# One gather of forty replaced by 128 one-row transfers from two other queues, in a graph message-passing kernel on one NeuronCore

## The chip, the cores and the metric

The kernel runs on one core of a Trainium2 chip, on the core's five engines: TensorE (PE), VectorE (DVE), ScalarE (ACT), GpSimd (POOL) and SyncE (SP), and on its 16 DMA engines. The metric is the device time of one execution in microseconds (us); lower is better.

## The reference

There are 12,500 nodes with 64 features and 212,500 edges with 64 features, sorted by destination. What matters of the reference:

```python
h = jnp.maximum(_layernorm(x, axis=-1), 0.0)
msg_in = jnp.concatenate([h[src], edge_x], axis=1)          # 212500 x 128
msg = jax.nn.relu(msg_in @ W_pre + b_pre)
z_sum = jax.ops.segment_sum(msg, dst, num_segments=num)
deg = jax.ops.segment_sum(jnp.ones(dst.shape, msg.dtype), dst, num_segments=num)
z = z_sum / jnp.maximum(deg, 1.0)[:, None]
out = jax.nn.relu(z @ W_up + b_up) + h
x = x + jnp.where(deg[:, None] > 0, out, h)
```

## The kernel before

The edges are cut into 415 chunks of 512 (CHUNK = J * P, J = 4 edges on each of 128 partitions), five chunks to a step (U = 5), 83 steps, and a tail of 20 edges. First h is computed and stored in DRAM as h_table, while the first ten chunks are worked on with raw rows of x. From chunk 15 (FIRST) on there is a loop of 40 bodies (BODIES); a body is two steps, ten chunks, one for each of the ten buffers comb[0..9] (RING).

Each engine runs its own copy of this loop, and semaphores order them:

- GpSimd, gather(): for each chunk four indirect DMAs, each of which fetches 128 rows of h_table (256 bytes each) by the indices in src_idx. So forty gathers a body. Before a chunk it waits until the chunk ten earlier, whose buffer it fills, has been turned.
- Sync: load_next_idx loads the indices of one step (src_idx has two buffers) once the gathers that read the buffer's old indices have landed; then five times load_next_edges, the edge features of a chunk; then store_result and load_next_part, results and inputs of the node update. This twice a body. Edge loads of a body are for the chunks 10i+15 to 10i+24.
- TensorE: turn(n) waits for edge_in and h_in of the buffer and transposes the chunk into PSUM, then multiply(n - 1) with W_pre, then sum_window(n - 2), a product with a one-hot of the destinations. Twice a body project().
- ScalarE: chunk(n) copies the transposed chunk out of PSUM (line 448); twice a body stage().
- VectorE: one-hots, bias and relu, the addition of the window's sums (its position is read into a register, line 753), and the node update.

Halfway through the loop TensorE and VectorE leave it once for a check on the indices, and go on with a second loop over the other bodies (MIDDLE).

At the end of the kernel a flag is read into a register on every engine (lines 329, 394, 482, 598, 870), and a general path is skipped.

Of the kernel before, what the change touches and what calls it, by code (L numbers as in the profile page):

```python
# [5 lines left out]
def gnn_kernel(nc, x, src, dst, edge, W_pre, b_pre, W_up, b_up, out):  # L6
    f32, i32 = mybir.dt.float32, mybir.dt.int32
# [29 lines left out]
    PAIRS = RAW // 2  # L37


    NK = N // P  # L40
    MAIN = NK * P
    REST = N - MAIN
# [29 lines left out]

    dst_steps = dst[0:TAIL0].rearrange("(i e) -> i e", i=STEPS)
    DROWS = STEPS // 16 * 16
    src_steps = src[0:TAIL0].rearrange("(i u p j) -> i p u j", i=STEPS, u=U, p=P)
    edge_chunks = edge[0:TAIL0, :].rearrange("(c p j) f -> c p j f", p=P, j=J)
    x_main = x[0:MAIN, :].rearrange("(p k) f -> p k f", k=NK)
# [4 lines left out]
    with ExitStack() as ctx:  # L82
        def sb(name, shape, dt=f32):
            return ctx.enter_context(nc.sbuf_tensor(name, shape, dt))
# [39 lines left out]

        comb = [sb(f"comb{k}", [P, J, F]) for k in range(RING)]
        src_idx = [sb(f"src_idx{k}", [P, U, J], i32) for k in range(2)]
        onehot = [sb(f"onehot{k}", [P, J, WIN]) for k in range(U)]
        comb_t = [sb(f"comb_t{k}", [F, J, P]) for k in range(2)]
        msg = [sb(f"msg{k}", [P, J, F]) for k in range(2)]
# [50 lines left out]

        edge_in = [sem(f"edge_in{k}") for k in range(RING)]
        h_in = [sem(f"h_in{k}") for k in range(RING)]
        idx_loads_begun, gathers_begun = sem("idx_loads_begun"), sem("gathers_begun")
        turned, evacuated, multiplied = sem("turned"), sem("evacuated"), sem("multiplied")
        msg_ready, onehot_ready, summed, added = sem("msg_ready"), sem("onehot_ready"), sem("summed"), sem("added")
# [21 lines left out]

        def after_loop(e):
            return LOOP_FIN * FIN + e * 2 * NP

        block = ctx.enter_context(nc.Block())

        @block.sync
        def _(sp):
# [73 lines left out]
            def load_more():  # L288
                sp.wait_ge(h_stored, 16 * (len(PIECES) + 1))
                for e in range(EXTRA):  # L290
                    sp.dma_start(more_x[e][:, :, :], nodes_of(x, after_loop(e), NP)).then_inc(more_in, 16)
                    sp.dma_start(more_h[e][:, :, :], nodes_of(h_table, after_loop(e), NP)).then_inc(more_in, 16)

            for i in range(2):
                load_next_idx(LAG + 2 * i, 1, i + 1)
                for u in range(U):
                    load_next_edges(FIRST + RING * i + u, U + u)
                if i == 0:
                    load_more()
                else:  # L300
                    load_part(2 * i - 1, 1)
                load_next_idx(LAG + 2 * i + 1, 0, i + 2)
                for u in range(U):
                    load_next_edges(FIRST + RING * i + U + u, u)
                if i == 0:
                    load_part(0, 0)
                else:
                    store_result(0, 0)
                    load_next_part(2, 0)
            with sp.Fori(2, BODIES) as i:  # L310
                load_next_idx(2 * i + LAG, 1, i + 1)
                for u in range(U):
                    load_next_edges(RING * i + (FIRST + u), U + u)
                store_result(2 * i - 3, 1)
                load_next_part(2 * i - 1, 1)
                load_next_idx(2 * i + (LAG + 1), 0, i + 2)
                for u in range(U):
                    load_next_edges(RING * i + (FIRST + U + u), u)
                store_result(2 * i - 2, 0)
                load_next_part(2 * i, 0)  # L320
            load_next_part(LOOP_FIN - 1, 1)
# [27 lines left out]
        @block.gpsimd  # L349
        def _(pool):  # L350
            pool.memset(ident[:, :], 0.0).then_inc(pool_prep, 1)
            pool.wait_ge(pool_prep, 1)
            pool.affine_select(out=ident[:, :], in_=ident[:, :], compare_op=ALU.not_equal, fill=1.0,
                               base=0, pattern=[[-1, P]], channel_multiplier=1).then_inc(consts_made, 1)
            pool.iota(iota[:, 0:WIN], pattern=[[1, WIN]], base=0, channel_multiplier=0,
                      allow_small_or_imprecise_dtypes=True).then_inc(consts_made, 1)

            pool.iota(base_min[:, :], pattern=[[FIN, STEPS]], base=-(LAG - 1) * FIN, channel_multiplier=0
                      ).then_inc(consts_made, 1)

            def gather(k, table, index):
                pool.sem_inc(gathers_begun, 1)  # L362
                for j in range(J):
                    pool.indirect_dma_start(  # L364
                        out=comb[k][:, j, 0:D], out_offset=None, in_=table[:, :],
                        in_offset=bass.IndirectOffsetOnAxis(ap=index[:, j:j + 1], axis=0),
                        bounds_check=None).then_inc(h_in[k], 16)

            for n in range(RAW):
                if n % U == 0:  # L370
                    pool.wait_ge(idx_in[n // U], 16)
                gather(n, x, src_idx[n // U][:, n % U, :])
            pool.wait_ge(h_stored, 16 * (len(PIECES) + 1))
            pool.wait_ge(idx_in[0], 32)
            for n in range(RAW, FIRST):
                pool.wait_ge(turned, n - (RING - 1))
                gather(n % RING, h_table, src_idx[0][:, n % U, :])
            with pool.Fori(0, BODIES) as i:  # L378
                pool.wait_ge(idx_in[1], 16 * i + 32)
                for u in range(U):  # L380
                    pool.wait_ge(turned, RING * i + (FIRST + u - (RING - 1)))  # L381
                    gather(U + u, h_table, src_idx[1][:, u, :])
                pool.wait_ge(idx_in[0], 16 * i + 48)
                for u in range(U):
                    pool.wait_ge(turned, RING * i + (FIRST + U + u - (RING - 1)))  # L385
                    gather(u, h_table, src_idx[0][:, u, :])
            pool.wait_ge(tail_in, 16 * 4)
            pool.indirect_dma_start(
                out=tail_comb[:, 0:D], out_offset=None, in_=h_table[:, :],
                in_offset=bass.IndirectOffsetOnAxis(ap=tail_src[:, 0:1], axis=0),  # L390
                bounds_check=None).then_inc(tail_h_in, 16)

            pool.wait_ge(flag_ready, 1)
            flag = pool.value_load(n_outside[0:1, 0:1], min_val=0, max_val=FLAG_MAX)
            with pool.If(flag > 0):
                pool.wait_ge(onehot_ready, CHUNKS)
                pool.iota(iota[:, :], pattern=[[1, GN]], base=0, channel_multiplier=0,
                          allow_small_or_imprecise_dtypes=True).then_inc(iota_wide, 1)
                with pool.Fori(0, GT) as t:
                    pool.wait_ge(g_in, 48 * t + 48)  # L400
                    pool.sem_inc(gathers_begun, 1)
                    pool.indirect_dma_start(
                        out=comb[0][0:GE, 0, 0:D], out_offset=None, in_=h_table[:, :],
                        in_offset=bass.IndirectOffsetOnAxis(ap=g_src[:, 0:1], axis=0),
                        bounds_check=None).then_inc(g_h_in, 16)
            with pool.Else():
                pool.nop()

        @block.scalar
        def _(act):  # L410
# [51 lines left out]
                        act.wait_ge(base_turned, 1)  # L462
                    clear(*ZEROINGS[n - ZERO0])
            act.wait_ge(acc_zero, 2 + len(ZEROINGS))
            with act.Fori(0, BODIES) as i:
                for u in range(RING):
                    chunk(RING * i + (FIRST + u), FIRST + u)
                    if u % U == 2:

                        act.wait_ge(added, RING * i + (FIRST + u - 2))  # L470
                        act.wait_ge(deg_added, RING * i + (FIRST + u - 2))
                        stage((2 * i + u // U) * FIN, HALF)
            act.wait_ge(turned, DONE)
            act.activation(comb_t[CHUNKS % 2][:, 0, 0:TAIL], ps_t[CHUNKS % 2][:, 0:TAIL], ACT.Copy).then_inc(evacuated, 1)

# [19 lines left out]
        def _(pe):  # L495
# [11 lines left out]
                                        dst_f[:, u * CHUNK + j:(u + 1) * CHUNK:J], ident[0:STEPS, 0:STEPS])  # L507
                last.then_inc(rel_turned, 1)

            def turn(n, k, uses):  # L510
                pe.wait_ge(edge_in[k], 16 * uses)
                pe.wait_ge(h_in[k], 16 * J * uses)
                for j in range(J):
                    last = pe.transpose(ps_t[k % 2][:, j * P:(j + 1) * P], comb[k][:, j, :], ident[:, :])  # L514
                last.then_inc(turned, 1)
# [42 lines left out]
            def body(i):  # L558
                for u in range(RING):
                    n, k = RING * i + (FIRST + u), FIRST + u  # L560

                    turn(n, k % RING, i + (2 if u < U else 3))
                    multiply(n - 1, k - 1)
                    sum_window(n - 2, k - 2)
                    if u % U == 3:
                        pe.wait_ge(staged, 2 * i + (u // U + 1))
                        project(HALF)

            with pe.Fori(0, MIDDLE) as i:
                body(i)  # L570
            pe.wait_ge(out_cols, 1)
            pe.matmul(ps_cnt[0:1, 0:2], ones[:, 0:1], outside[:, :], start=True, stop=False)
# [353 lines left out]
```

## Time and profile before

| | us |
|---|---|
| median of 3 runs (2115.56 to 2118.87) | 2117.6 |
| the profiled execution | 2117.23 |
| its span, first to last instruction | 2115.1 |
| GpSimd busy | 1587.6 (75%) |
| TensorE matmul busy | 1433.5 (68%) |
| VectorE busy | 970.1 (46%) |
| ScalarE busy | 324.2 (15%) |
| mean granted TensorE clock | 0.775 of full speed |

Busy time of an engine does not count register instructions, semaphores and the issue of DMAs; these stand in the profile under the engine's queue (SPq, ACTq and so on). Sync does nothing but such work, so it has no busy share. The 2.1 us between the span and the execution's time lie outside the first and last instruction.

### The profile page before, as it was taken

To read this page: it belongs to the slowest core of one execution; us is meant where nothing else is said; L and a number is where in the kernel's file an instruction comes from. 1 tells how busy PE (TensorE), PEld (TensorE's weight loads), DVE (VectorE), ACT (ScalarE), POOL (GpSimd) and SP (SyncE) were. 2 spreads that over 40 slices of the span, in tenths; PEclk is the share of its full clock that TensorE was granted. 3 is DMA by queue.
4 is the path that set the end of the run, shared out by engine and by line. 5 is a ranking of instruction groups with operands and counts; after the bars stand their busy time and mean duration, and the time that the engine had idled before them with its cause. 6 is when DMAs were issued, how large, how long until landed. Compare 5 with 4: busy or idle time off the path is not lost.

```text
span 2115.1 us, 33006 instructions
## 1 busy us (share of the span) xinstructions
PE 1433.5 (68%) x8994; PEld 1381.3 (65%) x8994; DVE 970.1 (46%) x2750; ACT 324.2 (15%) x587; POOL 1587.6 (75%) x1669
## 2 busy tenths in 40 slices
PE   1876666666767666776766767776666767676766
PEld 0866666666666666766656666676666667576666
DVE  6744444444444444444454444444444444444444
ACT  6411111111111111111111111111111111111111
POOL 7777777777777777777777777777777777777775
PEclk9877878787787777778677787777787787878777
DMA  6322333222222233322232223322222223332231
GB/s 174 86 56 56 60 63 59 56 56 55 56 56 56 56 58 63 60 56 56 56 56 56 56 56 60 64 58 55 56 56 56 56 56 57 62 61 56 56 58 22
DMA packets 370160, 127.05 MB, mean 60 GB/s; under 512 B 342210, under 2 KB 342476, under 8 KB 370060
## 3 DMA queue, kind: packets, MB, share of 16 engines
q1 hardware_dynamic: 316990, 72.34, 16.0%
q0 software_dynamic: 53152, 54.51, 14.6%
q8 instruction: 7, 0.11, 0.0%
q14 instruction: 11, 0.08, 0.0%
HBM read 120.30 MB, written 6.40 MB: 60 GB/s over the span
## 4 chain that ended last, share of the span: by engine, by line
POOL 70%; issue 24%; DVE 2%; POOLq 1%; PE 1%; ACT 1%; DMA 0%; DVEq 0%; SPq 0%; ACTq 0%
POOL comb L364 70%; ACT nodes L425 1%; DVE stats L637 1%; PE bank L520 1%; POOLq L362 0%; POOLq L385 0%; PE bank L530 0%; DMA nodes<-in_x_dram 0%; POOLq L378 0%; POOLq L381 0%; PE bank L514 0%; DMA comb<-h_table,src_idx 0%; DVE nodes L647 0%; DVE e_stats L637 0%; DVE acc L699 0%
## 5 line engine op out<-in xcount | busy, mean ns | idle before, releaser
L364 POOL DMA_INDIRECT comb<-h_table,src_idx x1620 | 1545.8, 954 | 495.4 <-issue 491.8
L514 PE MATMUL bank<-ident,comb 128*128 128x128 f32 x1660 | 340.9, 341 | 625.5 <-DMA comb<-h_table,src_idx 615.3
L749 DVE TENSOR_TENSOR msg<-bank,b_neg 128x512 f32<-128x512 f32 x415 | 286.9, 691 | 1000.2 <-PE bank L520 999.3
L514 PEld LDWEIGHTS bank<-ident,comb 128*128 128x128 f32 x1660 | 224.7, 172 | 674.2 <-issue 476.5
L520 PE MATMUL bank<-w_pre,comb_t 128*128 128x128 f32 x3320 | 635.3, 356 | 26.8 <-ACT comb_t L448 26.5
L520 PEld LDWEIGHTS bank<-w_pre,comb_t 128*128 128x128 f32 x3320 | 592.7, 267 | 28.7 <-issue 24.3
L530 PEld LDWEIGHTS bank<-onehot,msg 128*128 128x128 f32 x3320 | 563.3, 255 | 1.5 <-DVE msg L749 1.4
L530 PE MATMUL bank<-onehot,msg 128*128 128x64 f32 x3320 | 557.3, 327 | 1.0 <-DVE msg L749 1.0
L448 ACT ACTIVATE comb_t<-bank 128x512 f32<-128x512 f32 x415 | 247.6, 597 | 1743.4 <-PE bank L514 1743.3
L759 DVE TENSOR_REDUCE deg_win<-onehot 128x64 f32<-128x256 f32 x415 | 244.5, 589 | 58.2 <-issue 17.1
L742 DVE TENSOR_TENSOR onehot<-iota,rel_cols 128x256 f32<-128x256 f32 x415 | 176.4, 425 | 9.0 <-issue 8.9
L762 DVE TENSOR_TENSOR acc<-acc,bank 128x64 f32 x415 | 89.2, 215 | 35.7 <-PE bank L530 34.4
L764 DVE TENSOR_TENSOR acc<-acc,deg_win 128x64 f32 x415 | 94.2, 227 | 4.9 <-issue 0.3
L537 PE MATMUL bank<-w_up,sums 128*75 128x65 f32 x324 | 51.9, 252 | 2.7 <-ACT sums L453 2.7
L538 PE MATMUL bank<-b_last,sums 128*75 128x65 f32 x324 | 50.6, 247 | 0.0
L364 POOL DMA_INDIRECT comb<-in_x_dram,src_idx x40 | 39.9, 999 | 13.8 <-issue 11.9
L537 PEld LDWEIGHTS bank<-w_up,sums 128*75 128x75 f32 x324 | 40.7, 170 | 2.8 <-issue 2.8
L538 PEld LDWEIGHTS bank<-b_last,sums 128*75 128x75 f32 x324 | 39.4, 165 | 0.0
L453 ACT ACTIVATE sums<-acc 128x300 f32 (+1 forms) x81 | 36.4, 450 | 5.2 <-DVE acc L860 5.1
L774 DVE SCALAR_TENSOR_TENSOR upd<-bank,deg_inv 75x128 f32<-75x128 f32 (+1 forms) x82 | 23.5, 287 | 2.8
L778 DVE TENSOR_TENSOR res<-upd,xh 75x128 f32<-75x128 f32 x80 | 23.0, 287 | 2.8
L425 ACT ACTIVATE nodes<-nodes,shift,rstd 128x64 f32<-128x64 f32 x68 | 23.0, 426 | 3.3 <-DVE shift L667 3.3
(96 smaller groups left out, 151.3 us busy)
## 6 DMA issues: line engine op xcount, KB each, us to landing
comb<-in_edge_attr_dram SPq DMA_DIRECT2D x415, 128.0 KB, 2.8
comb<-h_table,src_idx POOLq DMA_INDIRECT x1620, 2.5
x_part<-in_x_dram SPq DMA_DIRECT2D x80, 37.5 KB
h_part<-h_table SPq DMA_DIRECT2D x80, 37.5 KB
out_dram<-res SPq DMA_DIRECT2D x80, 37.5 KB
nodes<-in_x_dram SPq DMA_DIRECT2D x3, 768.0 KB, 10.6
h_table<-nodes SPq DMA_DIRECT2D x3, 768.0 KB
src_idx<-in_src_dram SPq DMA_DIRECT2D x83, 10.0 KB
```

Of the source, the lines that this page charges most:

```text
L364: pool.indirect_dma_start(out=comb[k][:, j, 0:D], out_offset=None, in_=table[:, :], in_offset=bass.IndirectOffsetOnAxis(ap=index[:, j:j + ...
L448: act.activation(comb_t[k % 2][:, :, :], ps_t[k % 2][:, :].rearrange("p (j e) -> p j e", j=J), ACT.Copy).then_inc(evacuated, 1)
L514: last = pe.transpose(ps_t[k % 2][:, j * P:(j + 1) * P], comb[k][:, j, :], ident[:, :])
L520: last = pe.matmul(ps_m[k % 2][:, j * F:(j + 1) * F], comb_t[k % 2][:, j, :], w_pre[:, :], start=True, stop=True)
L530: last = pe.matmul(ps_w[k % 2][:, 0:WIN], msg[k % 2][:, j, :], onehot[k % U][:, j, :], start=(j == 0), stop=(j == J - 1))
L537: pe.matmul(o, sums[:, 0, q, 0:p], w_up[:, :], start=True, stop=False)
L538: last = pe.matmul(o, sums[:, 1, q, 0:p], b_last[:, :], start=False, stop=True)
L742: dve.tensor_tensor(onehot[k % U][:, :, :], iota[:, 0:WIN].unsqueeze(1).broadcast_to([P, J, WIN]), rel.unsqueeze(2).broadcast_to([P, J, WI ...
L749: dve.tensor_tensor(msg[k % 2][:, :, :], ps_m[k % 2][:, :].rearrange("p (j f) -> p j f", j=J), b_neg[:, :].unsqueeze(1).broadcast_to([P, J ...
L759: dve.tensor_reduce(deg_win[:, :], onehot[k % U][:, :, :].rearrange("p j w -> p w j"), AX.X, ALU.add).then_inc(deg_summed, 1)
L762: dve.tensor_tensor(z, z, ps_w[k % 2][:, 0:WIN], ALU.add).then_inc(added, 1)
L764: dve.tensor_tensor(deg, deg, deg_win[:, :], ALU.add).then_inc(deg_added, 1)
```

## The change

In bodies 1 to 39 the last of the four gathers of one chunk of ten (ROW_U = 2, so chunk 10i+17, buffer comb[7], column j = 3) is left out. Its 128 rows are fetched instead by 128 direct transfers of one row each: partitions 0 to 63 from Sync's queue and 64 to 127 from ScalarE's. For this Sync loads the 128 node numbers of that column into one partition (row_idx). Each of the two engines reads them into registers, eight at a time, and issues eight transfers whose DRAM address comes from the register; it does so eight times a body, after the work of chunks u = 2 to 9. Sync's rows of a body are those of the same body's chunk 17; ScalarE's are those of the next body's. TensorE's turn of that chunk waits for four more semaphores. Body 0 keeps all gathers, so it is taken out of GpSimd's and TensorE's loops, and ScalarE's last body, without rows, out of its loop.

```diff
+    ROW_U = 2
+    ROW_K = U + ROW_U
+    ROW_J = J - 1
+    ROW_HALF = P // 2
+    ROW_AT = range(2, 10)
+    ROW_CUTS = [q * ROW_HALF // len(ROW_AT) for q in range(len(ROW_AT) + 1)]
+    ROW_DONE = 16 * ROW_HALF // 2
...
+    src_tiles = src[0:TAIL0].rearrange("(c p j) -> c p j", p=P, j=J)
...
+        row_idx = sb("row_idx", [1, P], i32)
...
+        def fetch_rows(eng, kind, first, past, landed):
+            nodes_read = nc.values_load_multi_w_load_instructions(
+                row_idx[0:1, first:past], engines=[kind], min_val=0, max_val=N - 1,
+                skip_runtime_bounds_check_because="the sources are nodes")[1]
+            for p, node in zip(range(first, past), nodes_read):
+                eng.dma_start(comb[ROW_K][p:p + 1, ROW_J, 0:D], h_table[bass.ds(node, 1), :]).then_inc(landed, 16)
...
+            def load_row_idx(i):
+
+                if not isinstance(i, int) or i > 1:
+                    for h in range(2):
+                        sp.wait_ge(rows_by_act[h], ROW_DONE * (i - 1))
+                    sp.sem_inc(row_loads_begun, 1)
+                sp.dma_start(row_idx[:, :].unsqueeze(2), src_tiles[bass.ds(RING * i + (FIRST + ROW_U), 1), :, ROW_J:ROW_J + 1],
+                             allow_slow_non_contiguous=True).then_inc(row_idx_in, 16)
+
+            def load_body_edges(i, u, with_rows=True):
+                load_next_edges(RING * i + (FIRST + u), (U + u) % RING)
+                if with_rows and u in ROW_AT:
+                    q = u - ROW_AT[0]
+                    if q == 0:
+                        sp.wait_ge(row_idx_in, 16 * i)
+                        sp.sem_inc(row_loads_begun, 1)
+                    fetch_rows(sp, mybir.EngineType.SP, ROW_CUTS[q], ROW_CUTS[q + 1], rows_by_sp[q % 2])
...
             with sp.Fori(2, BODIES) as i:
                 load_next_idx(2 * i + LAG, 1, i + 1)
+                load_row_idx(i)
                 for u in range(U):
-                    load_next_edges(RING * i + (FIRST + u), U + u)
+                    load_body_edges(i, u)
                 store_result(2 * i - 3, 1)
                 load_next_part(2 * i - 1, 1)
                 load_next_idx(2 * i + (LAG + 1), 0, i + 2)
-                for u in range(U):
-                    load_next_edges(RING * i + (FIRST + U + u), u)
+                for u in range(U, RING):
+                    load_body_edges(i, u)
...
-            def gather(k, table, index):
+            def gather(k, table, index, tiles=J):
                 pool.sem_inc(gathers_begun, 1)
-                for j in range(J):
+                for j in range(tiles):
...
+                    gather(U + u, h_table, src_idx[1][:, u, :], ROW_J if row_tile and u == ROW_U else J)
...
+            gather_body(0, False)
+            with pool.Fori(1, BODIES) as i:
+                gather_body(i, True)
...
+            def body(i, with_rows):
                 for u in range(RING):
                     chunk(RING * i + (FIRST + u), FIRST + u)
+                    if with_rows and u in ROW_AT:
+                        q = u - ROW_AT[0]
+                        if q == 0:
+                            act.wait_ge(row_idx_in, 16 * i + 16)
+                            act.sem_inc(act_rows_begun, 1)
+                        fetch_rows(act, mybir.EngineType.Activation, ROW_HALF + ROW_CUTS[q], ROW_HALF + ROW_CUTS[q + 1],
+                                   rows_by_act[q % 2])
...
+            with act.Fori(0, BODIES - 1) as i:
+                body(i, True)
+            body(BODIES - 1, False)
...
+                    pe.wait_ge(h_in[k], 16 * (J - 1) * bodies + 16 * J * 2)
+                    for h in range(2):
+                        pe.wait_ge(rows_by_sp[h], ROW_DONE * bodies)
+                        pe.wait_ge(rows_by_act[h], ROW_DONE * bodies)
```

## Rows read from the trace of the kernel before

**Rows 1.** The page's chain that ended last, shares of the span.

```profile
POOL 70%; issue 24%; DVE 2%; POOLq 1%; PE 1%; ACT 1%; DMA 0%; DVEq 0%; SPq 0%; ACTq 0%
```

**Rows 2.** Timeline in the main loop: start us, duration us, [idle before].

```profile
1003.72 0.94 POOL L364 DMA_INDIRECT comb<-h_table,src_idx  x1 [0.30 <-issue]
1004.97 0.94 POOL L364 DMA_INDIRECT comb<-h_table,src_idx  x1 [0.30 <-issue]
```

**Rows 3.** Waits, whole span: us in total, times, longest us.

```profile
ACT comb_t L448 <- PE bank L514: 1743.3, 400, 11.6
...
PE bank L514 <- DMA comb<-h_table,src_idx: 615.3, 379, 3.5
POOL comb L364 <- issue: 503.7, 1653, 0.3
```

**Rows 4.** Busy time by stretch: the opening, and one body.

```profile
core 0: us, PE busy (x) PEld busy (x) DVE busy (x) ACT busy (x) POOL busy (x), PEclk, DMA share, GB/s
0.00:96.00 96.00, 45.79 (x326) 43.12 (x327) 73.07 (x320) 56.94 (x105) 70.16 (x79) 0.95 0.55 140
...
996.00:1046.00 50.00, 34.42 (x216) 33.12 (x216) 23.05 (x64) 6.66 (x12) 37.94 (x40) 0.76 0.30 56
```

**Rows 5.** Waits of Sync's own queue, 150 to 2050 us.

```profile
SPq L265 <- DMA comb<-h_table,src_idx: 1417.1, 76, 19.7
```

**Rows 6.** Timeline of Sync's queue, the last half body.

```profile
2047.84 0.40 SPq L216 DMA_DIRECT2D src_idx<-in_src_dram  x1
2048.49 3.70 SPq L220 DMA_DIRECT2D comb<-in_edge_attr_dram  x5
2052.39 0.47 SPq L286 DMA_DIRECT2D out_dram<-res  x1
2053.06 0.34 SPq L277 DMA_DIRECT2D x_part<-in_x_dram  x1
2053.49 0.38 SPq L278 DMA_DIRECT2D h_part<-h_table  x1
```

**Rows 7.** Sync's instructions by line: duration in ns, min/median/max.

```profile
L220 SPq DMA_DIRECT2D comb<-in_edge_attr_dram x415: 539/543/1722, 5.7 to 2051.7; - x139
L220 SPq FUSED_REGOPS  x380: 46/46/52, 160.6 to 2051.5; - x190
L220 SPq MOVE comb<-in_edge_attr_dram x380: 29/29/29, 160.6 to 2051.6; - x190
...
L242 SPq DMA_DIRECT2D base_row<-in_dst_dram x1: 293/293/293, 15.1 to 15.1; - x1
...
L277 SPq DMA_DIRECT2D x_part<-in_x_dram x80: 335/336/627, 91.8 to 2054.1; - x80
...
L278 SPq DMA_DIRECT2D h_part<-h_table x80: 330/375/550, 92.5 to 2054.5; - x80
```

**Rows 8.** Loads of one register by line: ns, min/median/max.

```profile
L329 SPq TENSOR_LOAD <-n_outside x1: 585/585/585, 2113.0 to 2113.0; - x1
...
L482 ACTq TENSOR_LOAD <-n_outside x1: 477/477/477, 2107.3 to 2107.3; - x1
...
L753 DVEq TENSOR_LOAD <-base_ok x415: 300/305/554, 58.4 to 2104.5; - x139
```

**Rows 9.** Timeline of ScalarE, then GpSimd, around the halfway check.

```profile
1104.80 0.60 ACT L448 ACTIVATE comb_t<-bank 128x512 f32<-128x512 f32 x1 [11.58 <-PE bank L514]
1108.46 0.60 ACT L448 ACTIVATE comb_t<-bank 128x512 f32<-128x512 f32 x1 [3.06 <-PE bank L514]
1110.56 0.60 ACT L448 ACTIVATE comb_t<-bank 128x512 f32<-128x512 f32 x1 [1.50 <-PE bank L514]
...
1113.10 0.60 ACT L448 ACTIVATE comb_t<-bank 128x512 f32<-128x512 f32 x1 [1.36 <-PE bank L514]
...
1103.11 0.94 POOL L364 DMA_INDIRECT comb<-h_table,src_idx  x1 [0.30 <-issue]
1104.36 0.94 POOL L364 DMA_INDIRECT comb<-h_table,src_idx  x1 [0.30 <-issue]
```

**Rows 10.** Timeline of Sync's queue, start of body 1.

```profile
109.54 0.39 SPq L216 DMA_DIRECT2D src_idx<-in_src_dram  x1
```

**Rows 11.** The page's instruction queues; gathers by line, landing in us min/median/max.

```profile
q8 instruction: 7, 0.11, 0.0%
q14 instruction: 11, 0.08, 0.0%
...
DMA to landing us min/median/max: 2.3/2.5/4.0
```

**Rows 12.** The last chunk's transposes on TensorE, and the span.

```profile
2098.41 0.64 PE L514 MATMUL bank<-ident,comb 128*128 128x128 f32 x4 [0.24 <-DMA comb<-h_table,src_idx]
...
core 0: 2115.1 us, clock 0.775
```

More of the change, by code:

```diff
@@ L37, in gnn_kernel @@
     PAIRS = RAW // 2
+    ROW_U = 2
[5 more added lines that the diff above has]
+    ROW_DONE = 16 * ROW_HALF // 2
+    assert all(sum(ROW_CUTS[q + 1] - ROW_CUTS[q] for q in range(h, len(ROW_AT), 2)) * 16 == ROW_DONE for h in range(2))
+    assert ROW_K == (FIRST + ROW_U) % RING and ROW_U <= ROW_AT[0]
     NK = N // P
@@ L182, in gnn_kernel @@
         h_in = [sem(f"h_in{k}") for k in range(RING)]
+        row_idx_in, row_loads_begun = sem("row_idx_in"), sem("row_loads_begun")
+        act_rows_begun = sem("act_rows_begun")
+        rows_by_sp, rows_by_act = ([sem(f"rows_by_{name}{h}") for h in range(2)] for name in ("sp", "act"))
         idx_loads_begun, gathers_begun = sem("idx_loads_begun"), sem("gathers_begun")
@@ L292, in load_more @@
                     sp.dma_start(more_h[e][:, :, :], nodes_of(h_table, after_loop(e), NP)).then_inc(more_in, 16)
+            def load_row_idx(i):
[13 more added lines that the diff above has]
+                    fetch_rows(sp, mybir.EngineType.SP, ROW_CUTS[q], ROW_CUTS[q + 1], rows_by_sp[q % 2])
             for i in range(2):
                 load_next_idx(LAG + 2 * i, 1, i + 1)
+                if i > 0:
+                    load_row_idx(i)
                 for u in range(U):
-                    load_next_edges(FIRST + RING * i + u, U + u)
+                    load_body_edges(i, u, i > 0)
                 if i == 0:
@@ L302, in _ @@
                 load_next_idx(LAG + 2 * i + 1, 0, i + 2)
-                for u in range(U):
-                    load_next_edges(FIRST + RING * i + U + u, u)
+                for u in range(U, RING):
+                    load_body_edges(i, u, i > 0)
                 if i == 0:
@@ L311, in _ @@
                 load_next_idx(2 * i + LAG, 1, i + 1)
+                load_row_idx(i)
                 for u in range(U):
-                    load_next_edges(RING * i + (FIRST + u), U + u)
+                    load_body_edges(i, u)
                 store_result(2 * i - 3, 1)
@@ L316, in _ @@
                 load_next_idx(2 * i + (LAG + 1), 0, i + 2)
-                for u in range(U):
-                    load_next_edges(RING * i + (FIRST + U + u), u)
+                for u in range(U, RING):
+                    load_body_edges(i, u)
                 store_result(2 * i - 2, 0)
@@ L377, in _, with gather_body @@
                 gather(n % RING, h_table, src_idx[0][:, n % U, :])
-            with pool.Fori(0, BODIES) as i:
+            def gather_body(i, row_tile):
                 pool.wait_ge(idx_in[1], 16 * i + 32)
@@ L381, in _ @@
                     pool.wait_ge(turned, RING * i + (FIRST + u - (RING - 1)))
-                    gather(U + u, h_table, src_idx[1][:, u, :])
+                    gather(U + u, h_table, src_idx[1][:, u, :], ROW_J if row_tile and u == ROW_U else J)
                 pool.wait_ge(idx_in[0], 16 * i + 48)
@@ L464, in _ @@
             act.wait_ge(acc_zero, 2 + len(ZEROINGS))
-            with act.Fori(0, BODIES) as i:
+            act.wait_ge(h_stored, 16 * (len(PIECES) + 1))
+            def body(i, with_rows):
                 for u in range(RING):
                     chunk(RING * i + (FIRST + u), FIRST + u)
+                    if with_rows and u in ROW_AT:
[5 more added lines that the diff above has]
+                                   rows_by_act[q % 2])
                     if u % U == 2:
@@ L508, in _, with turn @@
                 last.then_inc(rel_turned, 1)
-            def turn(n, k, uses):
+            def turn(n, k, uses, bodies=0):
                 pe.wait_ge(edge_in[k], 16 * uses)
-                pe.wait_ge(h_in[k], 16 * J * uses)
+                if isinstance(bodies, int) and bodies == 0:
+                    pe.wait_ge(h_in[k], 16 * J * uses)
+                else:
+                    pe.wait_ge(h_in[k], 16 * (J - 1) * bodies + 16 * J * 2)
+                    for h in range(2):
+                        pe.wait_ge(rows_by_sp[h], ROW_DONE * bodies)
+                        pe.wait_ge(rows_by_act[h], ROW_DONE * bodies)
                 for j in range(J):
@@ L560, in body @@
                     n, k = RING * i + (FIRST + u), FIRST + u
-                    turn(n, k % RING, i + (2 if u < U else 3))
+                    turn(n, k % RING, i + (2 if u < U else 3), i if u == ROW_U else 0)
                     multiply(n - 1, k - 1)
@@ L567, in body @@
                         project(HALF)
-            with pe.Fori(0, MIDDLE) as i:
+            body(0)
+            with pe.Fori(1, MIDDLE) as i:
                 body(i)
```

## Prediction

> **What bounds the kernel now.** I read the chain of waits first. It runs almost wholly through GpSimd's gathers: 70% of the span is inside them and 24% is "issue", the gap ahead of each [rows 1]. Then the timeline of GpSimd: in the main loop one gather begins 1.25 us after the one before, 0.94 us of work and 0.30 us of gap, without a break [rows 2]. 1660 gathers at 1.25 us are 2075 us of a 2115 us span. The reader is to see that nothing else sets the pace: in the list of waits GpSimd waits for "issue" alone, TensorE waits 615 us for gathers to land, and ScalarE 1743 us for TensorE [rows 3]. In a stretch of one body (50.0 us, ten chunks) ScalarE is busy 6.7 us, and TensorE 34 us at a granted clock of 0.76 [rows 4].
>
> The queue that is to take half the rows is Sync's. Between 150 and 2050 us it makes 76 waits, all in load_next_idx for gathers to land, 1417.1 us together, so 18.65 us of each half body of 25.0 us [rows 5]. It is therefore busy 6.35 us a half, **12.7 us a body**, and free 37.3 us. That is the room into which 64 rows must go. If it is not enough, Sync sets the pace, since GpSimd cannot begin a step before Sync has loaded the step's indices.
>
> **Removed.** In bodies 1 to 39 one gather of forty: 39 x 1.25 = 48.7 us of GpSimd's work, all of it on the path. Against the profiled execution's 2117.2 us (the runs' median, 2117.6, is the same within 0.02%) GpSimd alone would then give 2117.2 - 48.7 = **2068.5 us**, with a body of 48.75 us.
>
> **Added to Sync, per body.** (a) One row. Its transfer is a register sum for the address, a move and the DMA, as in the loop's other transfers at run-time addresses [rows 7]. The DMA's own time on the queue: 0.293 us for a static one-element load, 0.336 us for x_part, 0.375 us for h_part, which like the rows reads h_table [rows 7]. I take 0.336, the middle. Around it: the store of 2052.39 us ends at 2052.86 and x_part begins at 2053.06, after a register sum and a move, so 0.20 us; from x_part's end at 2053.40 to h_part at 2053.49, with the move alone, it is 0.09 us [rows 6]. Each row has a node of its own, so I take 0.20: a row costs 0.53 us (0.38 to 0.58), and 64 rows 34.0 us.
> (b) Node numbers into registers, eight per part. No row shows a load of several. One load on Sync takes 0.585 us, on ScalarE 0.477 us, on VectorE 0.305 us [rows 8]. With a gap as above, 0.65 us. The call asks for eight values at once, so I take one load per part, 8 x 0.65 = 5.2 us; the other end, one load per row, is 64 x 0.65 = 41.6 us.
> (c) load_row_idx and the semaphores: one DMA like src_idx's 0.40 us [rows 6], its register work, two waits on what ScalarE has fetched, two increments: 0.9 us.
> Together Sync's body is 12.7 + 34.0 + 5.2 + 0.9 = **52.8 us against GpSimd's 48.75**. It doesn't fit.
>
> The Trainium skill ("DMA: Bandwidth & Descriptors", Issuing engines are not separate DMA queues) says that issuing from several engines saves only the sequencer's time to start a DMA, usually small relative to the DMA. By that the rows would cost the queue about nothing and the time would be 2068.5 us; the trace does not agree, with 0.34 us on the queue for 37.5 KB and 0.29 us for four bytes.
>
> **Added to ScalarE.** 64 rows and 8 loads at its own 0.477 us, with ten copies whose sequencer part is short: 34 + 4.6 + about 3 = 42 us a body. It is under 48.75, so I cost it at nothing. What is queued behind a part is the next chunk's copy out of PSUM, at most one part (8 x 0.53 + 0.6 = 4.8 us) late, and TensorE's multiply behind that. If its rows were 0.1 us dearer it would reach 48. It also waits, after the copy of chunk 7 of a body, for the row numbers that Sync loads once chunk 9's gathers have landed, two chunks (10 us) later when Sync is on time and some 4 us when Sync runs late; the copy of chunk 8 and TensorE behind it wait too, which falls into the same slack as the next part.
>
> **Added to TensorE.** turn(17) of a body (and every chunk ten later) now waits for Sync's last row. Of the eight parts five stand in Sync's second half: 6.35 + 40 x 0.53 + 5 x 0.65 = 30.8 us after chunk 14's gathers have landed, while chunk 17's land 13.75 us after. So TensorE stands some 17 us once a body, with the multiply of chunk 16 behind it. I cost it at nothing: halfway through the run before, TensorE was held for 11.6 us, GpSimd's gathers went on at 1.25 us, and ScalarE's copies then came at 3.7, 2.1 and 2.5 us (8.3 us for three chunks) until it had caught up [rows 9]. GpSimd needs chunk 17's buffer only ten chunks later, some 45 us. The waits in load_next_edges want chunks turned that are nine back, which holds while the lag is about 17 us.
>
> **DMA engines.** 128 rows of 256 B are 32 KB, what the gather moved. The 16 engines are busy 0.30 of a body [rows 4], and edge loads keep their 0.543 us median issue in it [rows 7]; only in the opening, at 0.55, do issues stretch. I add nothing.
>
> **Sum.** Sync's chain begins with body 1, whose indices are issued at 109.54 us [rows 10]. From there Sync never waits, 39 bodies of B. After its last row: 2.5 us to land (as a gather) [rows 11], seven more chunks at 8.3 / 3 = 2.8 us, 19.4 us, and from the last chunk's transposes to the end as before, 2098.41 to 2115.1 = 16.7 us [rows 12]. The span is 109.5 + 39 B + 38.6, and the time outside the span 2.1 us: time = 150.2 + 39 B, if that is more than 2068.5. With B = 52.8 it is **2209 us**, 4.3% slower. The step at which it is no slower than before is B = 50.4; GpSimd is the bound below B = 49.2.
>
> **Rivals.**
> *The gathers stay the bound (faster).* It decides at B below 50.4, a row below 0.49 us. The one-element DMA gives 0.293 + 0.20 = 0.49: B = 50.2, 2108 us. If the row's address needs only the move, as h_part's does, a row is 0.336 + 0.09 = 0.43, B = 46 and the whole 48.7 us come: 2068.5. For it: both prices stand in the trace. Against: h_part shares its offset with x_part, and rows read h_table, where the DMA was dearest.
> *Sync's loop outgrows what its queue holds of the program (slower still).* A half body is some 35 instructions; 64 rows at three each and eight loads bring the body to about 280. At present the two instruction queues moved 18 packets in the whole run [rows 11], so no loop fetches itself anew. If this one does, each turn of it costs a transfer's way, 2.3 to 4.0 us by the gathers' landing [rows 11]: 39 x 2.5 = 98 us, 2307 us.
> The Trainium skill ("Runtime: NRT & Kernel Launch", Instruction fetch mechanics) speaks for it: most engines hold 512 instructions in two blocks of 256, and a taken branch to a block not held waits for its fetch. No row here shows such a stall.
> *One register load per row.* B = 12.7 + 34.0 + 41.6 + 0.9 = 89.2, 3629 us. The call's name and its eight-wide slice speak against.
> The same page's section gives about 200 ns per register even in bulk; eight would be 1.6 us and the time some 2520 us, an estimate from that page.
>
> **How the numbers follow.** A measurement of this kernel tells 0.2% from no change. Sync binds, its loop held: 0.52, 2121 to 2320 us, point 2209. Sync binds and fetches: 0.10, 2210 to 2420. One load per row: 0.03. So slower 0.65. Rows cheap enough: 0.30, 2068 to 2113. Between them, within 0.2%: 0.05. The prediction is 2209 us. Row prices of 0.38 to 0.58 us, and a part's load between one load's 0.65 us and twice its 0.585, give B from the floor to 12.7 + 37.1 + 9.4 + 0.9 = 60.1; I cut the top at B = 57.5, 2390 us, leaving out about 0.1 above, and reach down to the gathers' bound, 2066. The likeliest case alone is 2121 to 2320.
>
> **What would show each step.** Right: Sync's waits in load_next_idx all but vanish; GpSimd shows idle time released by the src_idx DMA, about 4 us a body; gathers still 1.25 us apart inside a step; x1581 of them from h_table; row DMAs on Sync at 0.53 us pitch and one load per part. A stall would show as more instruction packets and a gap at the loop's branch. Wrong: Sync still waits for gathers in each body and GpSimd has no gap (then a row cost under 0.47 us); or ScalarE's queue, not Sync's, is the one without waits; or the DMA on the queue is stretched to half a microsecond because two queues issue at once.

## The result and the profile after

The changed kernel takes 2068.39 us (median of 4 runs, 2066.92 to 2070.14) against 2118.23 us before: a ratio of 0.9767, interval 0.975 to 0.9784, 49.8 us faster. The forecast was 2209 us and slower. The time is the one that the first rival gave, 2068.5 us with the gathers as the bound, for a reason that it did not have. The profiled execution took 2070.14 us.

From the page: the chain that ended last, the gathers' group, and three queues (packets, MB, share).

```profile
SPq 67%; issue 21%; POOL 5%; DVE 2%; PE 2%; ACT 1%; DMA 1%; ACTq 1%; POOLq 0%; DVEq 0%
...
L409 POOL DMA_INDIRECT comb<-h_table,src_idx x1581 | 1509.1, 955 | 483.9 <-issue 475.0
...
q10 hardware_dynamic: 4992, 0.65, 0.2%
q8 instruction: 8, 0.13, 0.0%
q14 instruction: 16, 0.13, 0.0%
```

The chain has changed hands: before, GpSimd [rows 1]; now Sync's queue. Read alone, this says that the forecast's mechanism came true and Sync sets the pace. The next views contradict it. GpSimd's timeline in the main loop, then from the list of waits (us in total, times, longest) GpSimd's and TensorE's over the whole span, and Sync's between 120 and 2020 us:

```profile
1002.42 0.94 POOL L409 DMA_INDIRECT comb<-h_table,src_idx  x1 [0.30 <-issue]
1003.67 0.94 POOL L409 DMA_INDIRECT comb<-h_table,src_idx  x1 [0.30 <-issue]
```
```profile
POOL comb L409 <- issue: 486.8, 1596, 0.3
...
PE bank L583 <- DMA comb<-h_table: 289.3, 38, 12.1
```
```profile
SPq L289 <- DMA comb<-h_table,src_idx: 6.9, 2, 6.4
```

The gathers still come 1.25 us apart, as in [rows 2], and between 300 and 2000 us none waits over 0.3 us (over the whole span two wait for their indices, 3.9 us together; before, 4.0). At the same time Sync's wait for gathers has shrunk from 1417.1 us [rows 5] to 6.9 us: Sync has no room left. Both are true because the two are even. GpSimd's 39 gathers take 39 x (1509.1 + 483.9) / 1581 = 49.2 us a body. Sync's body is read from its timeline, from one load of row_idx to the next:

```profile
999.19 0.40 SPq L240 DMA_DIRECT2D src_idx<-in_src_dram  x1
999.98 0.62 SPq L324 DMA_DIRECT2D row_idx<-in_src_dram  x1
1000.86 2.18 SPq L244 DMA_DIRECT2D comb<-in_edge_attr_dram  x3
1004.23 3.31 SPq L233 DMA_DIRECT2D comb<-h_table  x8
1007.81 0.55 SPq L244 DMA_DIRECT2D comb<-in_edge_attr_dram  x1
1009.57 3.13 SPq L233 DMA_DIRECT2D comb<-h_table  x8
1012.96 0.55 SPq L244 DMA_DIRECT2D comb<-in_edge_attr_dram  x1
...
1048.25 0.40 SPq L240 DMA_DIRECT2D src_idx<-in_src_dram  x1
1049.04 0.61 SPq L324 DMA_DIRECT2D row_idx<-in_src_dram  x1
```

1049.04 - 999.98 = 49.1 us, where the forecast had 52.8. (The first two bodies with rows take 52.5 and 51.2 us, the other 36 on average 49.1, so the mean of all 38 is 49.25.) Within a part, eight rows take 3.13 us: (3.13 - 0.225) / 7 = 0.41 us a row, not 0.53. From the end of one edge load (1008.36) to the start of the next (1012.96) there are 4.6 us with a part between, against some 0.25 us without one [rows 6], so a part adds 4.35 us. The durations by line (ns, min/median/max) say which piece was wrong; they answer to [rows 7, 8]:

```profile
L233 ACTq DMA_DIRECT2D comb<-h_table x2496: 213/213/634, 113.7 to 2017.8; - x192
L233 SPq FUSED_REGOPS  x2496: 37/37/51, 114.6 to 2027.7; - x192
L233 SPq MOVE comb<-h_table x2496: 29/29/42, 114.7 to 2027.8; - x192
L233 SPq DMA_DIRECT2D comb<-h_table x2496: 219/225/311, 114.8 to 2027.8; - x192
```
```profile
L229 ACTq TENSOR_LOAD <-row_idx x312: 710/721/939, 112.8 to 2013.9; - x156
L229 SPq TENSOR_LOAD <-row_idx x312: 702/969/1021, 113.2 to 2023.8; - x156
```

Each row does have its register sum and its move, 0.41 - 0.225 = 0.19 us with their gaps, as forecast (0.20). It is the DMA that is short: 0.225 us, below every DMA that I had priced it by. The load of eight is dearer, 0.97 us for 0.585 of one.

### The profile page after: what moved, and what is told of

Its sections match the earlier page's. It is cut to its first block, busy times and chain, and to the rows that moved or that the text cites. A ratio compares the mean times of both kernels' runs of the same rounds, so it can differ in the third digit from the quotient of the medians.

```text
span 2068.3 us, 48986 instructions
## 1 busy us (share of the span) xinstructions
PE 1302.7 (63%) x8994; PEld 1233.5 (60%) x8994; DVE 961.3 (46%) x2750; ACT 319.7 (15%) x587; POOL 1550.9 (75%) x1630
## 4 chain that ended last, share of the span: by engine, by line
SPq 67%; issue 21%; POOL 5%; DVE 2%; PE 2%; ACT 1%; DMA 1%; ACTq 1%; POOLq 0%; DVEq 0%
SPq L233 34%; SPq L229 13%; SPq L244 11%; POOL comb L409 5%; SPq L240 2%; SPq L310 2%; SPq L301 2%; SPq L302 1%; SPq L324 1%; ACT nodes L474 1%; DVE stats L707 1%; PE bank L589 1%; SPq L293 1%; ACTq L233 0%; PE bank L599 0%
## 5 line engine op out<-in xcount | busy, mean ns | idle before, releaser
L409 POOL DMA_INDIRECT comb<-h_table,src_idx x1581 | 1509.1, 955 | 483.9 <-issue 475.0
L589 PE MATMUL bank<-w_pre,comb_t 128*128 128x128 f32 x3320 | 571.5, 327 | 282.7 <-ACT comb_t L497 280.2
L589 PEld LDWEIGHTS bank<-w_pre,comb_t 128*128 128x128 f32 x3320 | 512.0, 235 | 332.2 <-ACT comb_t L497 304.7
L599 PE MATMUL bank<-onehot,msg 128*128 128x64 f32 x3320 | 515.9, 310 | 0.6 <-DVE msg L819 0.6
L599 PEld LDWEIGHTS bank<-onehot,msg 128*128 128x128 f32 x3320 | 510.1, 234 | 1.4 <-DVE msg L819 1.3
L583 PE MATMUL bank<-ident,comb 128*128 128x128 f32 x1660 | 313.8, 323 | 305.3 <-DMA comb<-h_table 289.3
L497 ACT ACTIVATE comb_t<-bank 128x512 f32<-128x512 f32 x415 | 242.0, 593 | 1295.7 <-PE bank L583 790.5
L583 PEld LDWEIGHTS bank<-ident,comb 128*128 128x128 f32 x1660 | 242.4, 183 | 311.5 <-issue 302.2
L606 PE MATMUL bank<-w_up,sums 128*75 128x65 f32 x324 | 58.7, 274 | 151.0 <-ACT sums L502 151.0
L502 ACT ACTIVATE sums<-acc 128x300 f32 (+2 forms) x81 | 37.1, 458 | 408.6 <-DVE acc L834 243.2
```

The source lines that it names most:

```text
L409: pool.indirect_dma_start(out=comb[k][:, j, 0:D], out_offset=None, in_=table[:, :], in_offset=bass.IndirectOffsetOnAxis(ap=index[:, j:j + ...
L497: act.activation(comb_t[k % 2][:, :, :], ps_t[k % 2][:, :].rearrange("p (j e) -> p j e", j=J), ACT.Copy).then_inc(evacuated, 1)
L589: last = pe.matmul(ps_m[k % 2][:, j * F:(j + 1) * F], comb_t[k % 2][:, j, :], w_pre[:, :], start=True, stop=True)
L599: last = pe.matmul(ps_w[k % 2][:, 0:WIN], msg[k % 2][:, j, :], onehot[k % U][:, j, :], start=(j == 0), stop=(j == J - 1))
L606: pe.matmul(o, sums[:, 0, q, 0:p], w_up[:, :], start=True, stop=False)
```

## The experiments

Every ratio is to the kernel before on the same chip (medians 2114.3 to 2118.9 us). "By the formula" is the forecast's time = 150.2 + 39 B; B is Sync's body as the run's own trace shows it, (last - first row_idx load) / 38.

**1. Which of the two sets the pace: rows left out, or gathers put back.** First, the gather is left out and no row is fetched in its place. Second, all forty gathers stay and the rows go into a spare tile:

```
drop_only    -   if with_rows and u in ROW_AT:      +   if False:          (both queues; load_row_idx and turn's four waits out)
rows_extra   -   comb[ROW_K][p:p + 1, ROW_J, 0:D]   +   spare[p:p + 1, :]
             -   ROW_J if row_tile and u == ROW_U else J      +   J      (turn waits for all forty)
```

> The 39 gathers are left out and nothing is fetched in their place (that column of the buffer keeps old rows, so the result lacks 128 rows in each of 39 chunks). Theory G (the gathers are the bound, the rows are wholly covered): the same as the changed kernel, 2068 us within 4. Rival S (Sync's queue now sets the time, as the chain of waits of the changed kernel says with its 67%): without Sync's rows it is faster than the changed kernel, by 10 us or more.

> All forty gathers are kept and the rows are fetched as well, into a tile that nothing reads. Theory G: 2118 us as before the change, within 4, gathers 1.25 us apart, and Sync again waits about 1 us a body for gathers, since a body is 50.4 us and Sync's work 49.1. A rival in which the row transfers get in the way of the gathers (same DMA engines, same table) makes it slower than before by the price of the rows.

Without rows: 2063.38 us, ratio **0.9761** (0.9745 to 0.9777), not to be told from the change's 0.9767. With rows on top of forty gathers: 2119.32 us, **1.0024** (1.0013 to 1.0035). So the whole gain is the gather's, whatever the chain says: the 128 rows cost 0.24% on top of forty gathers, and nothing that can be told apart in place of the fortieth. Sync's waits for gathers, without rows (150 to 2020 us), then with rows and forty gathers (150 to 2050 us):

```profile
SPq L289 <- DMA comb<-h_table,src_idx: 1363.8, 76, 19.0
```
```profile
SPq L290 <- DMA comb<-h_table,src_idx: 49.4, 38, 2.0
```

The second is a gauge of Sync's own body: with forty gathers its body was 50.5 us, of which it waited 49.4 / 38 = 1.3 us, so 49.2 us are its work.

The Trainium skill ("DMA: Bandwidth & Descriptors", Issuing engines are not separate DMA queues) calls the time to start a DMA usually small beside the DMA. The time came out as that rule would have it, but not because of it: the rows and their loads filled some (1363.8 - 6.9) / 38 = 36 us of each Sync body.

**2. Is the room really used up: eight rows more, or fewer.** One more part of eight rows on Sync, into a spare tile; and 32 rows on Sync with 96 on ScalarE.

```
sp_plus8   +   if q in (1,):
           +       fetch_rows(sp, mybir.EngineType.SP, ROW_CUTS[q], ROW_CUTS[q + 1], more_rows, spare)
split32    -   ROW_HALF = P // 2      +   ROW_HALF = 32      (and ScalarE's cuts and counts to match)
```

> One part of eight rows more on Sync in each of 39 bodies, into a tile that nothing reads: 8 x 0.41 + 1.0 = 4.3 us. Theory G with the sum of the prediction (Sync full at 49.1 us): Sync becomes the bound, 150.2 + 39 x 53.4 = 2233 us, GpSimd waits for src_idx. Rival (Sync only looks full, its queue waits where the profile shows none): 2068 to 2090 us.

> 32 rows on Sync (eight parts of four) and 96 on ScalarE (eight parts of twelve). Sync's body falls by 32 x 0.41 = 13 us to about 35 us, ScalarE's queue rises by 32 x 0.37 = 12 us to about 45. Theory G: 2068 us within 4, and Sync waits some 13 us a body for gathers. Rival S: faster than the changed kernel. If ScalarE's chain of copies and parts is too long for the body, slower.

2344.41 us, **1.1089** (1.1071 to 1.1108), and 2328.01 us, **1.1008** (1.099 to 1.1027): both far slower than any sum of their rows. The instruction queue, which brings the engines their program, gives the reason (sp_plus8, split32). In the changed kernel it moved 16 packets, little more than before [rows 11]:

```profile
q14 instruction: 202, 1.65, 0.2%
```
```profile
q14 instruction: 206, 1.69, 0.2%
```

The 186 and 190 packets more are 4.9 for each turn of the loop: in both kernels one loop fetches its program anew each turn, which was the forecast's second rival. But Sync's loop, 275 instructions a turn counted in the trace and so four times the one of before (68), did not do it in the changed kernel, and with 300 it did. In split32 it is ScalarE's loop, of 336.

**3. What decides whether a loop is fetched anew: its size or its place.** Semaphore increments ahead of Sync's loop move it and change nothing in it:

```
pad32, pad64   +   for _ in range(32):        (64)
               +       sp.sem_inc(steps_past, 1)
               with sp.Fori(2, BODIES) as i:
plus8_pad32    the extra part of sp_plus8 with 32 increments
```

> The changed kernel with 32 semaphore increments that nobody waits for on Sync, once, ahead of its loop. They take a microsecond or two once. Theory F (a loop that reaches into a fourth block of 128 instructions is fetched anew at each turn; Sync's loop of 275 now lies in three, with borders before its 43rd and 171st instruction, and 32 more ahead of it put a third border before the 267th): Sync's body rises from 49.1 by about 3.1 us to 52.2, Sync becomes the bound, 150.2 + 39 x 52.2 = 2186 us, some five instruction packets more a body. Rival (what cost the extra part and the other split so much was time on the queue, not the place of the code): 2068 to 2072 us, instruction packets as before.

> The same with 64 increments: borders before the 107th and 235th instruction, three blocks. Theory F: 2068 us within 5, no packets more. Rival (the increments themselves, or the longer program, cost something): slower than the kernel with 32.

> One part of eight rows more on Sync, as before, with the 32 increments ahead of the loop: its 300 instructions then have borders before the 114th and 242nd, three blocks instead of four. Theory F with the sum of the prediction: Sync's body is 49.1 + 4.3 = 53.4 us, no stall, 2233 us; the run without the increments was 2344. Rival (place of the code means nothing): 2344 again.

With 32: 2196.74 us, **1.0374** (1.0356 to 1.0391). With 64: 2072.01 us, **0.9786** (0.977 to 0.9803). With the extra part and 32: 2228.68 us, **1.0518** (1.0501 to 1.0536), 116 us less than the same part without them. Sync's timeline at the loop's end and the instruction queue, with 32:

```profile
1053.44 0.37 SPq L303 DMA_DIRECT2D h_part<-h_table  x1
1056.84 0.42 SPq L241 DMA_DIRECT2D src_idx<-in_src_dram  x1
```
```profile
q14 instruction: 202, 1.65, 0.2%
```

The same two with 64:

```profile
1050.71 0.38 SPq L303 DMA_DIRECT2D h_part<-h_table  x1
1051.85 0.41 SPq L241 DMA_DIRECT2D src_idx<-in_src_dram  x1
```
```profile
q14 instruction: 17, 0.14, 0.0%
```

Over the branch the gap from h_part to src_idx is 3.0 us in place of 0.8. One packet is 1.65 MB / 202 = 8.2 KB. In Sync's stream a small gap (some 0.13 us) comes at every 128th instruction, and in ScalarE's too. Counted by these marks in the traces:

| loop | instructions | marks before its | blocks | packets in the run |
|---|---|---|---|---|
| the change, Sync | 275 | 43rd, 171st | 3 | 16 |
| pad64, Sync | 275 | 107th, 235th | 3 | 17 |
| plus8_pad32, Sync | 300 | 114th, 242nd | 3 | 17 |
| act_plus16 (below), ScalarE | 290 | 68th, 196th | 3 | 17 |
| pad32, Sync | 275 | 11th, 139th, 267th | 4 | 202 |
| sp_plus8, Sync | 300 | 18th, 146th, 274th | 4 | 202 |
| split32, ScalarE | 336 | 68th, 196th, 324th | 4 | 206 |

All fit: with two marks in it a loop is kept, with three it is fetched anew, which on Sync costs some 2.3 us at the branch and 0.3 us at each of the three marks. The change's own next mark would stand before its 299th instruction; by this count 24 instructions more ahead of the loop would bring it in (not run).

The Trainium skill ("Runtime: NRT & Kernel Launch", Instruction fetch mechanics) says 512 instructions in two blocks of 256 for most engines, with a stall where a branch leaves what is held. The stall is here. Whether the sizes are these, the places do not tell: if only every second mark were a border (pad32's 11th and 267th, sp_plus8's 18th and 274th, split32's 68th and 324th), the same three loops would lie in three blocks of 256, and the rest in two. The 4.9 packets a turn fit four blocks of 128, if a packet is one and one more is fetched beyond the loop's end, better than three of 256, which would be six packets; no run parts the two.

plus8_pad32 is also the forecast's mechanism without the fetch: B = (2141.4 - 111.0) / 38 = 53.4 us, by the formula 2234 us, measured 2228.68. GpSimd now waits for its indices, 145.6 us in the 32 bodies from 300 to 2000 us, 4.6 us a body:

```profile
POOL comb L416 <- DMA src_idx<-in_src_dram: 145.6, 59, 3.9
```

**4. What a row's DMA costs, and by what.** Sync's part as one transfer to eight partitions, with the node of its first row repeated; and 4 bytes a row in place of 256 on both queues (one run each).

```
eight_in_one   +   if kind == mybir.EngineType.SP:
               +       eng.dma_start(comb[ROW_K][first:past, ROW_J, 0:D],
               +                     h_table[bass.ds(nodes_read[0], 1), :].broadcast_to([past - first, D])
               ...
one_element    -   comb[ROW_K][p:p + 1, ROW_J, 0:D], h_table[bass.ds(node, 1), :]
               +   comb[ROW_K][p:p + 1, ROW_J, 0:1], h_table[bass.ds(node, 1), 0:1]
```

> Sync's part is one transfer of one row to eight partitions (a repeated source) instead of eight of one row each; ScalarE's as before. It leaves out 56 of Sync's 64 rows. For the price of a transfer on the queue: if it goes by the number of partitions or pieces, this one costs more than the single row's 0.225 us, towards x_part's 0.336 with 75 partitions. If every transfer costs the same and only the run's opening made the one-element load dear, it is 0.225 again. The time is the gathers' either way, 2068 us, with Sync waiting some 20 us a body.

> Each of the 128 transfers moves 4 bytes instead of 256 (it leaves out 63 of 64 features of these rows). For the price of a transfer on the queue: 0.225 us if the one-element load of the kernel before was dear (0.293) only because it stood in the opening; 0.29 if a one-element transfer is dearer than a row; less than 0.225 if the size counts. The time is the gathers', 2068 us.

2069.84 and 2069.78 us. The DMA on Sync's queue in each:

```profile
L233 SPq DMA_DIRECT2D comb<-h_table x312: 310/326/363, 113.6 to 2014.2; - x156
```
```profile
L233 SPq DMA_DIRECT2D comb<-h_table x2496: 219/225/311, 113.8 to 2027.8; - x192
```

Bytes don't matter here: 0.225 us for four as for 256. The shape does: 0.326 us for one row to eight partitions, close to the 0.336 of x_part [rows 7], the price that I gave to a row of one partition. That it is the number of partitions is not shown: the eight pieces and the repeated source came with it, and row_idx, 128 scattered numbers into one partition, takes 0.61 us (the timeline above). base_row's 0.293 us, also one element, was issued once, at 15.1 us; why it was dearer stays open. With Sync's rows cut to eight transfers a body the time is the same as with 64: again the gathers.

**5. Room on ScalarE, and other cuts.** Four parts of 16 rows on each queue; 48 rows on Sync and 80 on ScalarE; 16 rows more on ScalarE, into a spare tile.

```
parts16      -   ROW_AT = range(2, 10)      +   ROW_AT = range(2, 10, 2)
split48      -   ROW_HALF = P // 2          +   ROW_HALF = 48      (and ScalarE's cuts and counts to match)
act_plus16   +   if q in (1, 5): fetch_rows(act, ..., more_rows, spare)
```

> Four parts of 16 rows on each queue instead of eight of eight. Half the register loads: if a load of 16 takes about 1.4 us (0.585 for one, 0.969 for eight, 0.746 for four in the other split), Sync's body falls by 8 x 1.0 - 4 x 1.45 = 2.2 us to 46.9. Theory G (the gathers are the bound, Sync is only just under it): 2068 us within 4, and Sync waits some 2 us a body for gathers again. Rival S: faster. If the bursts on ScalarE (16 x 0.37 + 1.2 = 7.1 us, longer than a chunk) hold up TensorE beyond its slack: slower.

> 48 rows on Sync (eight parts of six), 80 on ScalarE (eight parts of ten). ScalarE's loop grows from 240 to 288 instructions and stays in three blocks of 128, so no fetch. Theory G: 2068 us within 4, Sync waits about 6 us a body. If ScalarE's chain (eight parts of 10 x 0.37 + 1.0 + 0.4 = 5.1 us, each ahead of the next copy) is already too long, slower, up to 2150.

> Two parts of eight rows more on ScalarE a body, into a tile that nothing reads: 2 x (8 x 0.37 + 1.0) = 8 us; its loop grows to about 290 instructions, three blocks. Theory G with ScalarE's sum of the prediction (42 us, under the gathers' 49): 2068 us within 4. Rival (ScalarE is as full as Sync): about 2118 + 39 x 8 - 48 less some slack, so over 2300.

parts16: 2067.14 us, **0.9775** (0.9759 to 0.9792), with Sync waiting for gathers again (65.0 us between 300 and 2000 us). act_plus16: 2072.31 us, **0.9807** (0.9791 to 0.9824). split48, with as many rows on ScalarE as act_plus16: 2237.01 us, **1.0585** (1.0567 to 1.0603), a miss, and no fetch (17 packets). Its chain, and its loads of row numbers:

```profile
ACTq 59%; issue 20%; PE 10%; ACT 7%; DVE 2%; POOL 1%; DMA 0%; DVEq 0%; SPq 0%; POOLq 0%
```
```profile
L231 ACTq TENSOR_LOAD <-row_idx x312: 1154/1768/2387, 111.9 to 2188.9; - x156
L231 SPq TENSOR_LOAD <-row_idx x312: 1007/1446/1803, 112.2 to 2186.8; - x156
```

ScalarE's loads of ten take 1.16 and 2.36 us by turns, where twelve took 0.96 in split32. Its cuts begin at 48, 58, 68, 78, ...: every second one is no multiple of four. Two kernels tell that price from the number of rows: split48 with its cuts moved to multiples of four, and the changed kernel with half of its cuts moved off them.

```
split48_aligned   +   ROW_CUTS = [0, 4, 8, 16, 24, 28, 32, 40, 48]
                  +   ACT_CUTS = [48, 60, 72, 80, 88, 100, 112, 120, 128]
parts_6_10        +   ROW_CUTS = [0, 6, 12, 22, 32, 38, 44, 54, 64]
```

> The same split as the one with 48 rows on Sync and 80 on ScalarE (ratio 1.0585), with the same number of rows, parts, loads and instructions on both queues; only the cuts between the parts are moved, so that every part begins at a multiple of four row numbers: Sync's parts are of 4, 4, 8, 8, 4, 4, 8, 8 rows, ScalarE's of 12, 12, 8, 8, 12, 12, 8, 8. Theory (a load of registers is dear where it doesn't begin at four row numbers: 2.36 us against 1.16 us for ten on ScalarE by turns, 0.96 us for twelve that do): ScalarE's loads are 6.7 us a body in place of 14.1, its queue no longer sets the pace, the gathers are the bound again, 2068 to 2075 us, ratio 0.977 to 0.982. Rival (80 rows on ScalarE ahead of its copies hold TensorE, and with it the pace, whatever the loads cost): ratio 1.04 to 1.06, as before the cuts were moved.

> The changed kernel with the same 64 rows and 8 parts on each queue and the same number of instructions; only the cuts are moved, to parts of 6, 6, 10, 10, 6, 6, 10, 10 rows, half of which don't begin at a multiple of four row numbers. Theory (loads are dear there): by the durations of the split with 48 rows on Sync, Sync's loads come to some 1.16 + 1.72 + 1.42 + 2.6 us, twice, 13.8 us a body in place of 7.75; Sync, which has no room left, gets a body of about 55.1 us, and by 150.2 + 39 B the time is about 2300 us (2250 to 2350), ratio 1.06 to 1.11, with GpSimd waiting for the src_idx DMA. Rival (a part costs the same however it is cut; what made the other split slow was ScalarE's 80 rows): 2068 to 2075 us, ratio 0.977 to 0.981.

2069.28 us, **0.9766** (0.9749 to 0.9782), and 2293.8 us, **1.0823** (1.0805 to 1.0841): the same rows, parts and instructions as split48 and as the change, a loss of 5.9% against before gone, and one of 8.2% made. The loads of the first; loads and row_idx of the second; and the second's waits on GpSimd (300 to 2000 us):

```profile
L231 ACTq TENSOR_LOAD <-row_idx x312: 717/834/1012, 112.3 to 2015.6; - x156
L231 SPq TENSOR_LOAD <-row_idx x312: 585/894/1051, 112.6 to 2018.4; - x156
```
```profile
L229 SPq TENSOR_LOAD <-row_idx x312: 1006/1582/2534, 112.0 to 2246.4; - x156
L324 SPq DMA_DIRECT2D row_idx<-in_src_dram x39: 607/616/632, 109.3 to 2201.3; - x39
```
```profile
POOL comb L409 <- DMA src_idx<-in_src_dram: 195.2, 31, 6.6
```

For parts_6_10 B = (2201.3 - 109.3) / 38 = 55.05 us, by the formula 2297 us. split48_aligned is as fast as the change, though Sync has room (its waits for gathers, 300 to 2000 us):

```profile
SPq L291 <- DMA comb<-h_table,src_idx: 186.2, 34, 6.5
```

No version here that fetches every row beats the change. Two gathers a body replaced were not tried: 38 gathers are 47.9 us, less than Sync's body already is with 64 rows, and the further 128 rows on ScalarE, at some 3 us for eight, would be 48 us on top of what it has.

## Why the prediction was wrong

**The removed gather: right.** 39 gathers at 1.25 us, 48.7 us forecast, 49.8 us measured; drop_only shows that this is the whole gain.

**"It doesn't fit": the step that failed.** It is the sum of Sync's body, and in it the price of a row's DMA, "I take 0.336, the middle". The terms against the forecast, us a body:

| term | forecast | measured |
|---|---|---|
| what Sync had | 12.7 | 12.7 [rows 5] |
| 64 rows | 34.0 (0.53 each) | 26.5 (0.41 each) |
| 8 loads | 5.2 (0.65 each) | 8.3 (0.97 + 0.07 around it) |
| row_idx, semaphores and the rest | 0.9 | 1.6 (what is left) |
| **B** | **52.8** | **49.1** |

The DMA was priced by rows that write 75 partitions and one of an early single issue; a DMA of one row to one partition, which no row of the main loop showed, takes 0.225 us. That is 64 x 0.11 = 7 us. The loads took 3 us of it back. This one price turned the forecast: with 26.5 us for the rows and its other terms as they were, B is 45.3, under the gathers' floor of 49.2. The range for a row reached down to 0.38 and so held 0.41; the point did not, and the sum had its threshold (50.4) in that range. Of the forecast's signs one from each list came: Sync's waits all but vanished (right), and GpSimd has no gap, with a row under 0.47 us (wrong). That both could hold at once, with the two even, it did not foresee.

**The formula: right, where Sync binds.** Four kernels whose Sync body is longer fall on it within 0.35%: 2234 for 2228.7 (plus8_pad32), 2297 for 2293.8 (parts_6_10), and with the fetch 2204 for 2196.7 (pad32, B = 52.65) and 2351 for 2344.4 (sp_plus8, 56.44). B is read from the same runs, so this tests the 150.2 us and that Sync sets the pace, not the price of a body. The mechanism was as written and began one part of eight rows later than forecast.

**The rivals.** "The gathers stay the bound" came true at B = 49.1, its floor, but not because the address needs only a move: it has both instructions, and the DMA itself was cheaper than each one listed. "Sync's loop outgrows what its queue holds" is a real mechanism, shown at 3.4 us a body in pad32 (52.65 - 49.25) and 3.0 in sp_plus8 (56.44 - 53.43 of plus8_pad32), within the 2.3 to 4.0 forecast; the change escapes it by its place. One load a part: right, at 0.97 us, not the 1.6 us that was its other price for a load of eight.

**ScalarE and TensorE at nothing: right.** TensorE stood for the rows 289.3 / 38 = 7.6 us a body where 17 was forecast, as Sync was not behind, and GpSimd saw nothing of it. ScalarE carries 16 rows more for 0.4% (0.9807 against 0.9767, each against the kernel before on its own chip). The intervals do not overlap, but the two profiled executions took the same time (2070.24 and 2070.14 us); what the 0.4% is stays open. In split32 ScalarE's 96 rows and the fetch came together and were not separated.

## What to carry to other kernels

Price a small DMA on its queue by a row of the same shape, not by its bytes, and if the sum of a queue comes within a few per cent of the bound, the decision lies in that one price: find that row, or call the forecast a coin toss. When two engines are even, the chain names whichever came last by a hair; the waits on both sides (neither waits) and a run without the added work show which of them sets the time. Before work is unrolled into a loop on a queue, count its instructions and what stands ahead of it, and start the loads of several registers at multiples of four elements.

## What the hardware showed unexpectedly

- A DMA's time on the issuing queue: 0.225 us on Sync and 0.213 on ScalarE for one partition, 4 or 256 bytes alike; 0.326 us for one row repeated to eight partitions; 0.61 us for 128 scattered numbers to one partition.
- Loads of several registers: on ScalarE eight took 0.72 us, twelve 0.96, sixteen 1.19, so 0.24 us for each further four; ten from a start at a multiple of four 1.16, ten from elsewhere 2.36. By these, fours counted from the first value go together if it stands at a multiple of four, and each other value costs some 0.2 us. That reading is inferred; it fits the medians here to about 0.2 us and was not tried beyond int32 numbers on one partition.
- A loop with three of the 128-instruction marks in it is fetched anew each turn (3.0 to 3.4 us on Sync), with two it is not; 32 instructions ahead of it turned a gain of 2.3% into a loss of 3.7%.
